# A Mamba mixer and a sparse feed-forward on one core: the out-projection in plain f32, and a new order of the scan and of the seam before it

## The chip, the core and the metric

The kernel runs on one core of a Trainium2 chip. A core has five engines with instruction queues of their own that meet only at semaphores: TensorE (PE: matmuls and transposes into PSUM; its weight loads are shown apart as PEld), VectorE (DVE), ScalarE (ACT), GpSimd (POOL) and SyncE (SP, which issues most DMAs here). The metric is the device time of one execution in microseconds (us).

## The reference

Input `x` is 2048 tokens of 512 features in f32. In the reference's terms:

```
h  = layernorm(x) * (1 + ca) + sa                 # shift, scale and gate rows come from silu(c) @ w_mod
zxbcdt = h @ in_proj_w.T                          # 512 -> z 1024, x 1024, B 128, C 128, dt 16
xBC = silu(causal conv over 4 tokens + bias);  dt = softplus(dt + dt_bias)
S_t = S_(t-1) * exp(dt*A) + dt * x B^T            # 16 heads of 64, state 128
y   = (C S + D_skip * x) * silu(z)
y   = y * rsqrt(mean(y*y) + eps) * norm_w
x   = x + ga * (y @ out_proj_w.T)                 # 1024 -> 512
h   = layernorm(x) * (1 + cb) + sb
x   = x + gb * (keep 2 of 4 (silu(h@w_gate) * (h@w_up)) @ w_down)
```

## The kernel before

Three stages follow each other, with a barrier of all engines between them.

**Project** (`project_stage`). Four blocks of 512 tokens. For each block PE makes 19 products of 128 output features (j = 0 the dt columns, 1 to 10 the x, B and C columns, 11 to 18 the z columns). A float32 operand is split into a high part in the format fp32r and a low rest, and `three_pass` (lines 74 to 82) multiplies high by high, high by low and low by high: three single-pass matmuls stand for one f32 product, 12 matmuls per j. ACT takes each product out of PSUM (`evacuate`), DVE convolves it (`convolve`, four instructions), ACT applies silu (`activate`), and SP stores it to DRAM (`xz_scratch`). Four PSUM banks turn over, so PE can run about three products ahead of ACT.

In the last block the decay tables are made as well. DVE and ACT compute dt by softplus in turns (`softplus_exponent`, `_ratio`, `_end`; ACT has the exponential and the logarithms); PE sums dt*A over the tokens of a chunk with three f32 matmuls after j = 14 (lines 789 to 791); DVE places sums and logarithms in two tables (`place_sums`), PE transposes them by quarters after j = 15 to 18 (`turn_table`), ACT keeps the high part (`high_table`), and DVE subtracts to get the low part (`low_table`). Between these stands the out-projection weight: it is loaded in pieces, multiplied by the norm weight and the gate (DVE, line 534), rounded to a high part (ACT, line 665), and the low part is subtracted by DVE for odd and POOL for even pieces. `turn_table` of one quarter waits for `low_table` of the one before. The three exponentials of decays (ACT, line 683) end the stage.

**Scan** (`scan_stage`). Sixteen chunks c of 128 tokens; each engine has one `body(c, ...)`, a loop of two chunks per turn. Around a chunk:

- PE: C times state (`off`, line 1291), the transposes of x1 of chunk c-2 (1283), decay segments (1247), C times B (1238), the chunk's own states from `xdl` (1305), `project_out` of chunk c-1 (24 single-pass matmuls by `three_pass`, lines 79 to 81, with the sum of squares, 1274, and the transposes of the next x, 1255, after the first 18), then y (1324, 1328).
- DVE: `yoff` (1060), the low part of y (`low_y`, 1105), masks (1046, 1054), the sum of squares over eight tiles (1109), the new state (1074), the mean square (1116), x1 = out * rms + x (`finish`, 1138) and its statistics (1122, 1125), then y = (y + skip) * silu(z) (`gate_y`, 1091 and 1099).
- ACT: the high part of y (`high_y`, 1196), exponentials (1158), the modulated g (1183), squares (1201), copies, and (x1 - mean)/deviation (`centre`, 1171).
- POOL: `invert_rms` (990), four small instructions for 1/deviation of x1 (`invert`, 976 to 985), `fade` (state times decay, 1005), `weigh_left` (`xdl`, 998), and the skip term D * x (`skip_part`, line 966), in this order.

**Feed-forward** (`ffn_stage`), 16 groups of matmuls; the change does not touch it.

## Time and profile before

| | us |
|---|---|
| median of 3 runs | 1152.82 (1152.75 to 1153.91) |
| the profiled execution, its own time | 1152.52 |
| its span | 1150.5 |
| PE busy in the span | 1048.1 (91%), 4886 matmuls |
| DVE busy | 797.8 (69%) |
| ACT busy | 403.8 (35%) |
| POOL busy | 200.0 (17%) |

The profiled execution took 2.0 us more than its span and stands 0.3 us under the median. Times of rows are microseconds from the start of the span. A row of a timeline gives start, length, engine (an engine's name with q is its queue), line and operation, output and inputs; the square brackets give how long the engine had stood idle before, and what released it. A matmul's own length covers its way through the array; from one start to the next is what it takes of PE. The granted clock is 1.00 for 2.4 GHz and 0.50 for 1.2 GHz.

### The profile page before, as it was taken

What the parts mean: (1) busy time and instruction counts of PE and PEld (TensorE: products, weight loads), DVE (VectorE), ACT (ScalarE), POOL (GpSimd) and SP (SyncE); (2) the same over time, 40 slices, a digit from 0 to 9 for tenths busy, and PEclk for the clock granted to TensorE, in tenths of its full rate; (3) what the DMA queues carried; (4) which work ended last, traced back from release to release, by engine and by line L of the source; (5) the groups of instructions that cost most, each with busy time, mean ns of one, the idle gap of its engine ahead of it and who ended that gap; (6) DMA issues with size and microseconds to landing.
All of it is one profiled execution on the core that took longest, in us unless ns stands there. A gap on an engine that the chain in (4) does not pass through costs nothing. (4 is left out here: it accounts for less than half of the span.)

```text
span 1150.5 us, 14799 instructions
## 1 busy us (share of the span) xinstructions
PE 1048.1 (91%) x4886; PEld 822.8 (72%) x4886; DVE 797.8 (69%) x1114; ACT 403.8 (35%) x681; POOL 200.0 (17%) x207
## 2 busy tenths in 40 slices
PE   5999999997688888888876899999999999999998
PEld 2767888875465666565655788888888888888886
DVE  4764948396488888889854566847576775847576
ACT  3442525245344443534333332313232232323221
POOL 1100000211346464645430000000000000000000
PEclk8999999999799999999987999999999999999999
DMA  5761333234334343334275020303135230302001
GB/s 186 228 205 43 106 96 109 64 101 128 123 101 133 100 132 107 131 117 132 91 229 210 19 74 0 109 0 109 35 110 184 70 112 0 109 0 91 0 1 74
DMA packets 74927, 114.25 MB, mean 99 GB/s; under 512 B 5201, under 2 KB 46161, under 8 KB 74897
## 3 DMA queue, kind: packets, MB, share of 16 engines
q1 hardware_dynamic: 65632, 87.66, 23.7%
q0 software_dynamic: 8544, 24.91, 6.8%
q10 hardware_dynamic: 720, 1.31, 0.4%
q8 instruction: 16, 0.26, 0.1%
q14 instruction: 15, 0.11, 0.0%
HBM read 78.20 MB, written 35.65 MB: 99 GB/s over the span
## 5 line engine op out<-in xcount | busy, mean ns | idle before, releaser
L79 PE MATMUL ps<-gT_h,gu_h 128*128 128x512 f32 x512 | 201.1, 393 | 10.3 <-DVE gu_l L1481 6.8
L80 PE MATMUL ps<-gT_l,gu_h 128*128 128x512 f32 x512 | 200.6, 392 | 0.0
L81 PE MATMUL ps<-gT_h,gu_l 128*128 128x512 f32 x512 | 200.4, 391 | 0.0
L1549 DVE TENSOR_TENSOR hid<-sg,ps 128x512 f32<-128x512 f32 x64 | 43.8, 686 | 144.1 <-PE ps L81 95.8
L79 PE MATMUL ps<-hT_h,win_h 128*128 128x512 f32 (+1 forms) x304 | 125.1, 411 | 7.0 <-ACT xraw L621 4.1
L80 PE MATMUL ps<-hT_l,win_h 128*128 128x512 f32 (+1 forms) x304 | 122.3, 402 | 0.0
L81 PE MATMUL ps<-hT_h,win_l 128*128 128x512 f32 (+1 forms) x304 | 121.1, 398 | 0.0
L79 PEld LDWEIGHTS ps<-gT_h,gu_h 128*128 128x128 f32 x512 | 97.0, 189 | 31.4 <-issue 7.1
L81 PEld LDWEIGHTS ps<-gT_h,gu_l 128*128 128x128 f32 x512 | 97.0, 189 | 20.3
L80 PEld LDWEIGHTS ps<-gT_l,gu_h 128*128 128x128 f32 x512 | 97.1, 190 | 20.1
L79 PE MATMUL ps<-dn_h,hs_h 128*128 128x512 f32 x256 | 100.0, 391 | 2.0 <-DVE hs_l L1531 2.0
L80 PE MATMUL ps<-dn_l,hs_h 128*128 128x512 f32 x256 | 99.6, 389 | 0.0
L81 PE MATMUL ps<-dn_h,hs_l 128*128 128x512 f32 x256 | 99.6, 389 | 0.0
L1467 ACT ACTIVATE hs_h<-hid 128x512 fp32r<-128x512 f32 x64 | 39.6, 630 | 169.1 <-DVE hid L1526 92.9
L1456 ACT ACTIVATE sg<-ps 128x512 f32<-128x512 f32 x64 | 38.0, 596 | 169.7 <-PE ps L81 169.6
L424 DVE SCALAR_TENSOR_TENSOR conv<-xraw,cw,conv 128x512 f32<-128x512 f32 x120 | 92.8, 773 | 4.2
L79 PEld LDWEIGHTS ps<-hT_h,win_h 128*128 128x128 f32 x304 | 58.7, 193 | 22.3 <-ACT xraw L621 5.0
L81 PEld LDWEIGHTS ps<-hT_h,win_l 128*128 128x128 f32 x304 | 58.2, 191 | 13.5
L80 PEld LDWEIGHTS ps<-hT_l,win_h 128*128 128x128 f32 x304 | 58.2, 191 | 13.0 <-issue 1.0
L1305 PE MATMUL ps<-xdl,btok 128*128 128x512 f32 x64 | 39.9, 756 | 29.0 <-POOL xdl L998 28.4
L1054 DVE SCALAR_TENSOR_TENSOR M<-M,cbm 128x512 f32<-128x512 f32 x64 | 59.1, 963 | 3.2 <-ACT M L1158 1.5
L79 PEld LDWEIGHTS ps<-dn_h,hs_h 128*128 128x128 f32 x256 | 48.0, 188 | 13.4 <-issue 2.0
(191 smaller groups left out, 1872.9 us busy)
## 6 DMA issues: line engine op xcount, KB each, us to landing
xz_scratch<-stage SPq DMA_DIRECT2D x72, 256.0 KB, 2.3
ffn_raw<-w_gu SPq DMA_DIRECT2D x32, 512.0 KB, 3.4
xz<-xz_scratch SPq DMA_DIRECT2D x16, 640.0 KB, 3.9
xz<-xz_scratch SPq DMA_DIRECT2D x16, 512.0 KB, 3.6
ffn_raw<-w_down SPq DMA_DIRECT2D x16, 512.0 KB, 4.3
win_raw<-w_in SPq DMA_DIRECT2D x8, 580.0 KB, 4.9
xblk<-x POOLq DMA_DIRECT2D x4, 1024.0 KB, 7.7
wm<-w_mod POOLq DMA_DIRECT2D x4, 1024.0 KB, 6.2
```

The source lines that it names most:

```text
L79: pe.matmul(out, lh, rh, start=(start and i == 0), stop=False)
L80: pe.matmul(out, lh, rl, start=False, stop=False)
L81: last = pe.matmul(out, ll, rh, start=False, stop=(stop and i == n - 1))
L424: dve.scalar_tensor_tensor(out=u, in0=xraw[:, t, k:k + TB], scalar=cw[:, t, k:k + 1], in1=u, op0=ALU.mult, op1=ALU.add).then_inc(sem("conv ...
L1054: dve.scalar_tensor_tensor(out=m, in0=m, scalar=HUGE, in1=cbm[:, :].unsqueeze(1).broadcast_to([P, 4, P]), op0=ALU.min, op1=ALU.mult).then_ ...
L1305: last = pe.matmul(pair[:, n, :], btok[:, :], xdl[:, n * 512:(n + 1) * 512], start=True, stop=True)
L1456: act.activation(sg[:, j % 2, :], gate_bank[j % 2], ACT.Silu).then_inc(sem("gate_silu"), 1)
L1467: act.activation(hs_h[:, j, :], hid[:, j, :], ACT.Copy).then_inc(sem("hs_high"), 1)
L1549: dve.tensor_tensor(hid[:, j, :], sg[:, j % 2, :], up_bank[j % 2], ALU.mult)\
```

## The change

The out-projection weight stays one f32 tile, loaded by one DMA before the last block and scaled in place there (`scale_weights`); `y_h`, `y_l`, `wo_h`, `wo_l` and all that made them are gone, and `project_out` is eight plain f32 matmuls. In the last block, softplus stands right after the first convolution (DVE) and after j = 2 (ACT), the sums after j = 5, the table quarters after j = 8, 9, 10 and 12, with their high and low parts made before the transposes, so that ACT only copies them; silu of the convolutions lags by 5 products instead of 3. In the scan, the skip term moves from POOL to ACT as eight instructions into a doubled tile, POOL's `fade` and `weigh_left` come ahead of `invert`, and the sum of squares becomes three additions.

The project stage, cut:

```diff
-        self.wo_h = sb("wo_h", [P, CT, D], F32R)
-        self.wo_h_at = nc.sbuf_top
-        self.wo_l = sb("wo_l", [P, CT, D], F32R)
-        self.wo_l_at = nc.sbuf_top
+        self.wo = sb("wo", [P, CT, D])
+        self.wo_at = nc.sbuf_top
+        self.spare = sb("spare", [P, CT, D])
+        self.spare_at = nc.sbuf_top
...
                 pool.wait_ge(sem("win_low"), NWP)
-                pool.wait_ge(sem("dt_turned"), NB + 1)
+                pool.wait_ge(sem("mod_product"), 6)
...
-                pool.wait_ge(sem("product_ready"), (NB - 1) * NJ + 1)
-                for t in range(3):
-                    pool.dma_start(wo_raw[:, t, :], w_out[t]).then_inc(sem("wo_first"), 16)
...
+                pool.dma_start(wo_f[:, :, :], w_out.rearrange("t p d -> p t d")).then_inc(sem("wo_loaded"), 16)
...
+                    dve.tensor_copy(by_row_r[:, :, 0:NCH], sums.rearrange("p c h -> p h c")).then_inc(sem("sums_high"), 1)
...
+                    dve.tensor_tensor(d, ln, turn_bank[0][:, 0:NC], ALU.subtract).then_inc(sem("sums_high"), 1)
+                    dve.wait_ge(sem("sums_high"), 1)
+                    dve.tensor_tensor(by_row[:, :, 32:32 + NCH], sums.rearrange("p c h -> p h c"),
+                                      by_row_r[:, :, 0:NCH].bitcast(F32), ALU.subtract).then_inc(sem("rows_placed"), 1)
...
+                    dve.tensor_copy(by_col_r[:, :, NH:2 * NH], rest).then_inc(sem("sums_high"), 1)
                     ends = turn_bank[0][:, NC:2 * NC]
-                    dve.tensor_tensor(ends, ends, ln, ALU.add).then_inc(sem("sums_placed"), 1)
...
+                    dve.tensor_tensor(ends, ends, ln, ALU.add).then_inc(sem("ends_ready"), 1)
+                    dve.wait_ge(sem("sums_high"), 3)
+                    dve.tensor_tensor(by_col[:, :, 32 + NH:32 + 2 * NH], rest, by_col_r[:, :, NH:2 * NH].bitcast(F32),
+                                      ALU.subtract).then_inc(sem("cols_placed"), 1)
...
+                def scale_weights():
+
+                    dve.wait_ge(sem("wo_loaded"), 16)
+                    dve.wait_ge(sem("mod_row"), 6)
...
+                        ins = dve.scalar_tensor_tensor(out=wo_f[:, t, :], in0=wo_f[:, t, :], scalar=nw[:, t:t + 1],
+                                                       in1=modrow[:, 2, :], op0=ALU.mult, op1=ALU.mult)
+                    ins.then_inc(sem("wo_scaled"), 1)
...
                         convolve(b, t)
-                        if t == 2:
+                        if has_next and t == 2:
                             add_dt_bias(b)
...
-                        if not has_next and t in (3, 5, 7):
-                            (softplus_exponent, softplus_ratio, softplus_end)[(3, 5, 7).index(t)]()
-                    keep_tail(b)
+                        if not has_next and t == 0:
+                            add_dt_bias(b)
+                            softplus_exponent()
+                            softplus_ratio()
+                            softplus_end()
+                        if not has_next and t == 2:
+                            place_sums()
                     if has_next:
+                        keep_tail(b)
                         split(b + 1, 3, slot)
...
+                scale_weights()
                 block_body(NB - 1, False, None)
-                weights_out()
...
+                def keep_table(q):
...
+                        act.activation(flat[:, half * 512:(half + 1) * 512], table_bank[q % 2][half], ACT.Copy)\
+                           .then_inc(sem("table_kept"), 1)
...
+                def softplus_logs():
+
+                    act.activation(arow[:, :], alog[:, :], ACT.Exp)
+                    act.wait_ge(sem("dt_neg"), 1)
+                    act.activation(e, na, ACT.Exp).then_inc(sem("dt_exp"), 1)
+                    act.wait_ge(sem("dt_one"), 1)
+                    act.activation(ln, t1, ACT.Ln).then_inc(sem("dt_ln"), 1)
+                    act.wait_ge(sem("dt_floored"), 1)
+                    act.activation(ln, t1, ACT.Ln).then_inc(sem("dt_logged"), 1)
...
+                def decays():
+
+                    act.wait_ge(sem("sums_ready"), 1)
+                    act.wait_ge(sem("ends_ready"), 1)
...
+                    lag = 3 if has_next else 5
                     for j in range(NJ):
                         evacuate(b, j)
-                        if 3 <= j < 3 + NXBC:
-                            activate(b, j - 3)
+                        if not has_next and j == 2:
+                            softplus_logs()
+                        if lag <= j < lag + NXBC:
+                            activate(b, j - lag)
...
+                            decays()
+                        if not has_next and j in (9, 10, 11, 13):
+                            keep_table((9, 10, 11, 13).index(j))
...
+                    pe.wait_ge(sem(("rows_placed", "cols_placed")[q // 2]), 1)
                     if q == 0:
-                        pe.wait_ge(sem("sums_placed"), 1)
-                    else:
-                        pe.wait_ge(sem("table_low"), q)
+                        pe.wait_ge(sem("dt_kept"), NB)
+                    if q == 1:
+                        pe.wait_ge(sem("decays_made"), 3)
+                    if q >= 2:
+                        pe.wait_ge(sem("table_kept"), 2 * q - 2)
...
-                        if not has_next and j == 14:
+                        if not has_next and j == 5:
...
-                        if not has_next and j >= 15:
-                            turn_table(j - 15)
+                        if not has_next and j in (8, 9, 10, 12):
+                            turn_table((8, 9, 10, 12).index(j))
```

The scan stage, cut:

```diff
-                        invert(c - 1, 1 - r)
                     if nxt:
                         fade(c + 1)
                         weigh_left(c + 1, 1 - r)
+                    if prev:
+                        invert(c - 1, 1 - r)
                     if isinstance(c, int) and c == NCH - 2:
                         for k in range(2):
                             pool.wait_ge(sem(f"g_stored{k}"), 32 + 32 * (NCH // 4))
...
-                        pool.wait_ge(sem("gated"), c + 1)
-                        skip_part(c + 1, 1 - r)
 
...
                 weigh_left(0, 0)
...
-                fade(0)
                 over_chunks(pool, body)
...
-                        low_y(c - 1)
                     if nxt:
...
+                                dve.wait_ge(sem("out_ready"), c)
                             dve.wait_ge(sem(f"z_loaded{r}"), turn(c, r) * 16 + 16)
...
+                    for level, n in enumerate((CT // 2, CT // 4)):
+                        dve.tensor_tensor(ysq[:, 0:n, :], ysq[:, 0:n, :], ysq[:, n:2 * n, :], ALU.add)\
+                           .then_inc(sem("squares_step"), 1)
+                        dve.wait_ge(sem("squares_step"), c * 2 + level + 1)
+                    dve.tensor_tensor(ysum[:, :], ysq[:, 0, :], ysq[:, 1, :], ALU.add)\
                        .then_inc(sem("squares_summed"), 1)
...
+
+                    act.wait_ge(sem(f"xbc_loaded{r}"), turn(c, r) * 16 + 16)
+                    if not (isinstance(c, int) and c <= 1):
+                        act.wait_ge(sem("gated"), c - 1)
+                    for t in range(CT):
+                        last = act.activation(dx[:, r, t, :], xz[:, r, t, :], ACT.Copy, scale=mx.dskip[:, t:t + 1])
+                    last.then_inc(sem("dx_made"), 1)
 
...
                     act.wait_ge(sem("gated"), c + 1)
-                    if not (isinstance(c, int) and c == 0):
-                        act.wait_ge(sem("out_ready"), c)
-                    act.activation(y_h[:, :, :], y[:, :, :], ACT.Copy).then_inc(sem("y_high"), 1)
-
...
@@ -1214,6 +1172,7 @@
                     if prev2:
                         high_g(c - 2, r)
                     if nxt:
+                        skip_part(c + 1, 1 - r)
                         keep_x(c + 1, 1 - r)
                         keep_b(c + 1)
                     if prev:
...
-                    parts = [(y_h[:, t, :], y_l[:, t, :], mx.wo_h[:, t, :], mx.wo_l[:, t, :]) for t in range(CT)]
-                    three_pass(pe, out_bank, parts[:6], stop=False)
+                    pe.wait_ge(sem("gated"), c + 1)
+                    for t in range(6):
+                        pe.matmul(out_bank, y[:, t, :], mx.wo[:, t, :], start=(t == 0), stop=False)
                     pe.wait_ge(sem("squares_summed"), c + 1)
...
+                    for t in range(6, CT):
+                        last = pe.matmul(out_bank, y[:, t, :], mx.wo[:, t, :], start=False, stop=(t == CT - 1))
+                    last.then_inc(sem("out_ready"), 1)
 
```

ACT in the last block of the project stage, before, from the evacuations of j = 1 to 3 on (`xraw<-ps` is an evacuation, `stage<-conv` a silu, `steps` the softplus values):

```order
L618 ACTIVATE dtT<-ps 128x512 [waits dt_turned,product_ready]
L621 ACTIVATE xraw<-ps 128x512 [waits tail_kept,product_ready] x3
L642 ACTIVATE stage<-conv 128x512 [waits stored0,conv_step]
L621 ACTIVATE xraw<-ps 128x512 [waits tail_kept,product_ready]
L642 ACTIVATE stage<-conv 128x512 [waits stored1,conv_step]
L621 ACTIVATE xraw<-ps 128x512 [waits tail_kept,product_ready]
L642 ACTIVATE stage<-conv 128x512 [waits stored2,conv_step]
```

The same place now:

```order
L586 ACTIVATE dtT<-ps 128x512 [waits dt_turned,product_ready]
L589 ACTIVATE xraw<-ps 128x512 [waits tail_kept,product_ready] x2
L608 ACT_TABLE_LOAD
L608 ACTIVATE arow<-alog 128x16
L610 ACTIVATE steps<-steps 128x256 [waits dt_neg]
L612 ACT_TABLE_LOAD
L612 ACTIVATE steps<-steps 128x256 [waits dt_one]
L614 ACTIVATE steps<-steps 128x256 [waits dt_floored]
L589 ACTIVATE xraw<-ps 128x512 [waits tail_kept,product_ready] x3
L629 ACT_TABLE_LOAD [waits stored0]
L629 ACTIVATE stage<-conv 128x512 [waits conv_step]
```

The evacuation of j = 3 now stands behind all three of softplus's ACT steps, the last of which waits for DVE's `dt_floored`.

POOL in the scan's loop from a chunk's `invert_rms` on, before (rows of ISA and REGISTER_ALU count loops and wait):

```order
L990 TENSOR_TENSOR rms<-rms,neghalf 128x1 [waits rms_step]
L975 ISA
L976 TENSOR_TENSOR rstd_s<-mv_s,eps 128x1 [waits x1_step]
L978 ISA
L979 TENSOR_TENSOR offset<-zero,mv_s 128x1 [waits x1_rstd]
L981 REGISTER_ALU
L982 TENSOR_TENSOR rstd_s<-rstd_s,neghalf 128x1 [waits x1_rstd]
L984 REGISTER_ALU
L985 TENSOR_TENSOR offset<-offset,rstd_s 128x1 [waits x1_rstd]
L1005 ISA [waits state_made]
L1005 TENSOR_TENSOR faded<-state,decays 128x1024
L998 ISA [waits states_ready,x_kept]
```

and now:

```order
L953 TENSOR_TENSOR rms<-rms,neghalf 128x1 [waits rms_step]
L968 ISA [waits state_made]
L968 TENSOR_TENSOR faded<-state,decays 128x1024
L961 ISA [waits states_ready,x_kept]
L961 TENSOR_TENSOR xdl<-xtok,left 128x1024
L938 ISA
L939 TENSOR_TENSOR rstd_s<-mv_s,eps 128x1 [waits x1_step]
L941 ISA
L942 TENSOR_TENSOR offset<-zero,mv_s 128x1 [waits x1_rstd]
```

`faded` and `xdl` now stand ahead of the wait for x1's statistics (`x1_step`), and the small instructions of `invert` behind them.

## Rows read from the trace of the kernel before

**Rows 1.** Stretches: length, PE, PEld, DVE, ACT, POOL busy (instructions), granted clock, DMA.
```profile
250.40:291.20 40.80, 26.02 (x112) 20.12 (x110) 29.18 (x45) 25.08 (x39) 5.15 (x5) 0.87 0.39 110
291.20:333.10 41.90, 34.66 (x179) 23.44 (x179) 26.04 (x35) 12.91 (x21) 18.13 (x18) 0.84 0.37 126
333.10:575.20 242.10, 205.44 (x1207) 149.80 (x1205) 208.68 (x248) 104.38 (x182) 130.11 (x117) 0.96 0.36 117
575.20:611.80 36.60, 21.59 (x104) 15.75 (x104) 17.18 (x24) 11.70 (x22) 11.15 (x16) 0.82 0.64 206
611.80:1150.50 538.70, 527.47 (x2304) 434.68 (x2304) 353.72 (x496) 151.46 (x231) 8.36 (x11) 0.99 0.20 68
```
**Rows 2.** Waits in the steady scan, 333.1 to 575.2: total, times, longest.
```profile
PE ps L1305 <- POOL xdl L998: 25.8, 13, 2.1
```
**Rows 3.** Timeline of one chunk of the scan, first half.
```profile
428.37 1.95 PE L1305 MATMUL ps<-xdl,btok 128*128 128x512 f32 x4 [2.06 <-POOL xdl L998]
...
431.10 0.39 PE L81 MATMUL ps<-wo_h,y_l 128*128 128x512 f32 x1
...
431.33 0.40 PE L79 MATMUL ps<-wo_h,y_h 128*128 128x512 f32 x1
...
432.23 1.98 DVE L1109 TENSOR_REDUCE ysum<-ysq 128x128 f32<-128x1024 f32 x1
```
**Rows 4.** Timeline of the same chunk, second half, to the next chunk's states.
```profile
436.69 0.94 POOL L990 TENSOR_TENSOR rms<-rms,neghalf 128x1 f32<-128x1 f32 x1 [4.93 <-DVE rms L1116]
...
439.13 0.75 DVE L1138 SCALAR_TENSOR_TENSOR x<-ps,rms,xres 128x512 f32<-128x512 f32 x1 [1.93 <-PE ps L81]
...
440.91 0.19 POOL L976 TENSOR_TENSOR rstd_s<-mv_s,eps 128x1 f32<-128x1 f32 x1 [3.29 <-DVE mv_s L1125]
...
441.87 0.69 DVE L1099 TENSOR_TENSOR y<-dx,xz 128x512 f32<-128x512 f32 x1
...
442.44 0.19 PEld L1291 LDWEIGHTS ps<-state,xz 128*128 128x128 f32 x1 [0.24 <-issue]
...
442.57 1.90 POOL L1005 TENSOR_TENSOR faded<-state,decays 128x1024 f32<-128x1024 f32 x1
442.65 0.81 ACT L1171 ACTIVATE xn_s<-x,offset,rstd_s 128x512 f32<-128x512 f32 x1 [3.13 <-POOL offset L985]
442.87 0.19 PEld L1291 LDWEIGHTS ps<-state,xz 128*128 128x128 f32 x1 [0.24 <-issue]
443.20 1.82 DVE L1099 TENSOR_TENSOR y<-dx,xz 128x512 f32<-128x512 f32 x1
443.51 0.57 PEld L1283 LDWEIGHTS ps<-ident,xn_s 128*128 128x128 f32 x4 [0.46 <-ACT xn_s L1171]
...
444.40 0.42 PEld L1238 LDWEIGHTS ps<-xz 128*128 128x128 f32 x2
444.43 2.35 POOL L998 TENSOR_TENSOR xdl<-xtok,left 128x1024 f32<-128x1024 f32 x1
...
446.92 0.67 PE L1305 MATMUL ps<-xdl,btok 128*128 128x512 f32 x1 [1.91 <-POOL xdl L998]
```
**Rows 5.** DVE's waits from 150 to 222: total, times, longest.
```profile
DVE conv L420 <- ACT xraw L621: 30.4, 2, 16.6
```
**Rows 6.** Instructions on `steps` in two stretches: length, DVE, ACT busy, clock, DMA.
```profile
243.80:247.60 3.80, 3.48 (x6) 0.00 (x0) 1.00 0.12 35
253.10:255.70 2.60, 1.98 (x5) 0.00 (x0) 0.60 0.02 4
```
**Rows 7.** Timeline around the seam: PE's last block, then the scan's first instruction.
```profile
253.40 0.61 PE L79 MATMUL ps<-hT_h,win_h 128*128 128x512 f32 x1 [2.76 <-ACT xraw L621]
...
277.09 1.58 PE L767 MATMUL ps<-ident,by_col 128*128 128x128 f32 x8 [2.63 <-DVE seg_rows L516]
...
291.18 0.10 POOL L1030 MEMSET zero<- 128x1 f32 x1 [4.87 <-POOLq L281]
```
**Rows 8.** The page on the stores of the project stage: KB each, us to landing.
```profile
xz_scratch<-stage SPq DMA_DIRECT2D x72, 256.0 KB, 2.3
```

More of the change, by code:

```diff
@@ L149, in build @@
             project_stage(nc, sem, sb, ps, x, w_in, w_out, conv_w, conv_b, dt_bias, a_log, d_skip, norm_w, c, w_mod,
-                          xz_dram, ident, upto, after, keep_low, ones, neghalf, eps, modrow, modcol, dt, mx,
+                          xz_dram, ident, upto, after, ones, neghalf, eps, modrow, modcol, dt, mx,
                           over, g_at)
@@ L506, in place_sums @@
-                    ends = turn_bank[0][:, NC:2 * NC]
-                    dve.tensor_tensor(ends, ends, ln, ALU.add).then_inc(sem("sums_placed"), 1)
-                def low_table(q):
-                    table, blocks = quarters[q]
-                    dve.wait_ge(sem("table_high"), q * 2 + 2)
-                    rows = table[32:64, blocks, :].rearrange("p b t -> p (b t)")
-                    for half in range(2):
-                        part = rows[:, half * 512:(half + 1) * 512]
-                        ins = dve.tensor_tensor(part, ps[32:64, 6 + half, :], part, ALU.subtract)
-                    ins.then_inc(sem("table_low"), 1)
@@ L634, in high_table @@
                     for half in range(2):
-                        act.activation(flat[:, half * 512:(half + 1) * 512], ps[:, 6 + half, :], ACT.Copy,
-                                       scale=keep_low[:, q // 2:q // 2 + 1]).then_inc(sem("table_high"), 1)
+                        act.activation(flat[:, half * 512:(half + 1) * 512], table_bank[q % 2][half], ACT.Copy)\
[11 more added lines that the diff above has]
+                    act.wait_ge(sem("ends_ready"), 1)
+                    for dst, src in ((mx.grown.rearrange("p c h -> p (c h)"), turn_bank[0][:, 0:NC]),
+                                     (mx.left[:, :, :].rearrange("p c h -> p (c h)"), turn_bank[0][:, NC:2 * NC]),
+                                     (mx.whole.rearrange("p c h -> p (c h)"), turn_bank[1][:, 0:NC])):
+                        act.activation(dst, src, ACT.Exp).then_inc(sem("decays_made"), 1)
                 def activate(b, t):
@@ L792, in block_body @@
                               .then_inc(sem("sums_ready"), 1)
-                        if not has_next and j >= 15:
-                            turn_table(j - 15)
+                        if not has_next and j in (8, 9, 10, 12):
+                            turn_table((8, 9, 10, 12).index(j))
                     if first:
@@ L1087, in gate_y @@
                         tiles = slice(half * CT // 2, (half + 1) * CT // 2)
-                        part = dx[:, tiles, :]
+                        part = dx[:, r, tiles, :]
                         dve.wait_ge(sem("y_summed"), c * 2 + half + 1)
@@ L1144, in _ @@
                 over_chunks(dve, body)
-                low_y(NCH - 1)
                 sum_squares(NCH - 1)
@@ L1203, in body @@
                 def body(c, r, prev, prev2, nxt):
-                    if prev:
-                        high_y(c - 1)
                     if nxt:
@@ L1224, in _ @@
                 keep_b(0)
+                skip_part(0, 0)
                 over_chunks(act, body)
-                high_y(NCH - 1)
                 square_y(NCH - 1)
@@ L1276, in project_out @@
                         turn_x(c + 2, r)
-                    three_pass(pe, out_bank, parts[6:], start=False).then_inc(sem("out_ready"), 1)
+                    for t in range(6, CT):
+                        last = pe.matmul(out_bank, y[:, t, :], mx.wo[:, t, :], start=False, stop=(t == CT - 1))
+                    last.then_inc(sem("out_ready"), 1)
                 def turn_x1(c, r):
```

117 lines of the change are left out of this document (20 added, 97 removed).

## Prediction

> **What bounds the kernel now.** I read the busy time by stretch first, then the waits inside the scan, then one chunk of its timeline from one `states` matmul to the next, then the seam. The stretches [rows 1] show where PE is not full: of the 40.8 us of the seam (250.4 to 291.2) it works 26.0, of the 242.1 us of the steady scan 205.4. In the feed-forward it works 527.5 of 538.7, and the change doesn't touch that. The steady stretch holds 13 chunks, 242.1 / 13 = 18.62 us each.
>
> In the scan PE waits for `xdl` of POOL 13 times, 25.8 us in all, 1.98 a chunk [rows 2]. Followed around one chunk [rows 3, 4], the loop closes through POOL: states at 428.37, PE until DVE takes the finished out-projection at 439.13 (10.76 us), x1 and its statistics until POOL starts at 440.91 (1.78), the small instructions of `invert` until 442.57 (1.66), `fade` until 444.43 (1.86), `xdl` and the handover until the next states at 446.92 (2.49). The sum is 18.55, the period itself. Nothing else needs to be as long as that: DVE also stands idle 1.93 before x1 [rows 4].
>
> In the seam PE stops 2.76 us for an evacuation that ACT has put behind a silu, and later 2.63 us before a table quarter [rows 7]; behind PE the last low parts and exponentials run on until the scan's first instruction at 291.18.
>
> **The scan, part by part.** Out-projection on PE: a single-pass matmul takes 0.23 us from start to start (431.10 to 431.33 [rows 3]), so 24 take 5.5. A plain f32 matmul of the same shape is two records, 0.43 us apart (442.44 to 442.87 [rows 4]), so eight take 6.9. This part alone costs PE 1.3 us a chunk. Is PE then the bound? Its busy time is 205.4 / 13 = 15.8 a chunk at a clock of 0.96 [rows 1], about 15.2 at full clock; with 1.3 more, 16.5. The change can therefore not bring the chunk under some 16.3 to 16.5.
>
> Order on POOL: `fade` and `xdl` leave the loop that runs through x1. What is late next is the loop through the sum of squares, because POOL's `invert` now stands behind `fade` and `xdl`, which stand behind `invert_rms`. From one states to the next it is: states four passes of 0.43 (1.72), two segments of 0.23 (0.46), six f32 matmuls (5.16), the sum of squares and the handover through DVE to POOL (about 0.6, an estimate, since in rows 4 DVE was late for another reason), `invert_rms` 0.94, `fade` 1.86, `xdl` 1.90 (taken at the length of `fade`, an instruction of the same shape; its row has 2.35), `invert` and handover 1.74 (440.91 to 442.65), `centre` 0.86 (442.65 to 443.51), transposes, segments and C times B 1.31 (443.51 to 444.40 and 0.42) [rows 4]. Sum 16.55. The third chain, PE's y, the gating on DVE and `yoff`, comes out at about the same place: out-projection ready at 10.1, y at 13.3, two pairs of gating instructions until some 15.2, `yoff` 1.2 after that. I take 16.6 a chunk, 2.0 less than now: 13 x 2.02 = 26.3 us. Bounds: 16.3 (PE's work alone) gives 30, 17.6 (a rival below) gives 13.
>
> What lies beside it: `high_y` and `low_y` go, the reduction of 1.98 us [rows 3] becomes three additions of 512, 256 and 128 elements (the gating multiply of 512 took 0.69 [rows 4], so about 1.4 in all), and POOL's `dx` is no longer in DVE's way. All of it is DVE time off the chains above; I count nothing for it but that DVE keeps up. The skip term's eight ACT instructions are not in the trace; by `centre`, four times as wide and 0.81 long, they cost between 0.2 and 0.5 each, 1.6 to 4 us a chunk. ACT is busy 104.4 of 242.1 us [rows 1]; they stand after the second exponentials and before the copy of x, which waits for PE's transposes late in the chunk, so up to some 3.5 us are hidden and the excess would delay `xdl`. I take nothing.
>
> The first chunks (291.2 to 333.1) have no full loop: one f32 out-projection more (+1.3), against an unstalled gating instruction and an earlier new state. I take -0.5, between -2 and +1.5. The end (575.2 to 611.8): the last out-projection no longer waits for the two parts of y (about -2), but this stretch runs partly at the lower clock (0.82 on average [rows 1]); there, where every pass takes twice as long, eight f32 matmuls cost up to 3.4 more than 24 single passes. I take 0, between -2.3 and +3.
>
> **The seam.** The weights' DMA and eight scalings move ahead of the last block: DVE stands idle there 30.4 us in two pieces, one of 16.6 [rows 5]; eight instructions of about 0.75 fit. POOL's blanking of the tables moves into the other piece. Both cost nothing; without that cover the scalings would cost 6 us. Softplus: DVE's three first steps about 1 us, ACT's exponential, then the ratio 3.5 and the end 2.0 [rows 6] with handovers, some 7.8 us after PE turned dt. PE meanwhile has j = 3, 4 and 5 to do, 3 x 12 x 0.23 = 8.3 us, into the three banks that are free although ACT, inside softplus, evacuates nothing. So PE should reach the sums just as they may start; what softplus is longer than that, PE waits. Queued behind ACT's waits are the evacuations of j = 3 to 5; they are done while the sums run.
>
> PE's end then follows from its work. At 250.6 it had finished 13 products (253.40 less the wait of 2.76 [rows 7]). Add sums of six passes of half the columns (1.3), four table quarters of 8 transposes (about 1.1 each, 4.4), 0.5 for small stalls, and six products of 2.78 (16.7): 273.5. The last evacuation 0.6, its store 2.3 [rows 8] and the issue 0.4, the barrier 0.3: 277.1 in place of 291.2. Gain 14.1. Bounds: 17 with quarters at 0.85 and no stalls, 8 if ACT's table loads and waits stall PE as they did.
>
> The work at the start is the same but for four small POOL instructions, which I count at nothing.
>
> **Sum.** 14.1 + 26.3 + 0.5 = 40.9 off the profiled execution's 1152.5, which is 0.3 under the median of the runs: 1111.6.
>
> **Rivals.** (1) *The statistics wait for POOL.* VectorE and POOL hold each other up: the gating multiply takes 0.69 in one place and 1.82 beside `fade` [rows 4]. `bn_stats` of x1 would now fall into `xdl`, and no row shows it beside a POOL instruction. If it waits for `xdl`'s end (about 12.5 after states, in place of 10.9), `invert` starts 1.0 later and a chunk takes 17.6: 13 x 1.02 = 13.3, with the rest 1124.6. For it speaks the 1.82, against it that the multiply reads two tiles in SBUF and `bn_stats` one. The Trainium skill, page "SBUF — State Buffer", section "Who interferes with whom", says that a VectorE instruction with at most one SBUF input, outside the two-port modes, does not contend with GpSimd, and names copies, casts and tensor_scalar for those modes. By that rule this rival falls and 1111.6 stands; no run here shows it for statistics. (2) *Half of the seam.* ACT's three changes of tables and its waits for DVE stall PE again at j = 6 to 9: gain 7, 1119. (3) *PE alone.* `invert_rms` unhindered and shorter handovers leave PE's work as the bound, 16.2 to 16.3: 1106. (4) *Slower, through the clock.* The plain f32 passes cost 0.86 each if PE runs them at 1.2 GHz. If every chunk's out-projection ran there, a chunk would take 16.6 + 6.9 = 23.5 and the kernel 1152.5 - 14.6 + 13 x 4.9 = 1202; it is slower than before from 19.8 a chunk. For it: the scan's clock is 0.96 and not 1, and the wait for `xdl` lies right before the out-projection. Against it: that wait goes, and where PE hardly waits, in the feed-forward, the clock is 0.99 [rows 1]. (5) *Nothing comes of it*: another wait holds 18.6 a chunk and the stage still ends with its slowest engine, 1152.
>
> **How the numbers follow.** The forecast of 1111.6 (1107 to 1118 around it) has 0.5; rival 1 0.18, rival 2 0.12, rival 3 0.12, rival 4 0.05, rival 5 0.03. Leaving out the last two and the ends of the others, the range is 1103 to 1127. A difference of 0.2%, about 2.3 us, is what a measurement can tell from none: faster 0.92, same 0.03, slower 0.05.
>
> **What would show it.** Two f32 records of 0.43 for each out-projection matmul, 16 in a chunk; states to states about 16.6, PE's wait for `xdl` gone and in its place a short one for `centre` or none; POOL's `invert` starting right behind `xdl`. `bn_stats` of 0.7 shows rival 1 wrong, one of 2 us shows it right. In the seam the sums near 231, no stall above 1 us, the scan's first instruction near 277. The prediction is wrong if chunks stay above 18, or if PE's passes in them are 0.86 apart.

## The result: 1111.1 us, and the profile after

The changed kernel takes 1111.11 us in the median of four runs (1109.52 to 1111.87), the kernel before 1152.78. The ratio is 0.9636, with a 95% interval of 0.962 to 0.9653. The forecast was 1111.6.

These are the stretches of the profiled execution after, cut at the same places of the program as those of before [rows 1]: seam, first chunks, 13 steady chunks, end of the scan, feed-forward. Columns: PE, PEld, DVE, ACT and POOL busy, the granted clock, the share of the DMA engines, GB/s.

```profile
250.40:275.80 25.40, 21.84 (x99) 17.52 (x97) 8.91 (x14) 8.81 (x16) 0.00 (x0) 0.97 0.47 135
275.80:318.60 42.80, 35.90 (x167) 22.27 (x168) 22.44 (x37) 20.20 (x45) 13.57 (x17) 0.82 0.35 123
318.60:534.98 216.38, 212.72 (x1104) 124.59 (x1102) 150.03 (x260) 121.34 (x273) 83.59 (x103) 1.00 0.38 131
534.98:571.40 36.42, 24.14 (x92) 12.28 (x92) 13.30 (x25) 9.97 (x20) 7.06 (x14) 0.81 0.62 204
571.40:1110.10 538.70, 526.94 (x2304) 434.47 (x2304) 353.78 (x496) 151.49 (x231) 8.36 (x11) 0.99 0.20 68
```

The seam is 25.4 us long instead of 40.8, the steady scan 216.4 instead of 242.1 (16.64 a chunk for 18.62), and the other three stretches are what they were within 1 us. In the steady scan PE is now busy for 212.7 of 216.4 us, at a clock of 1.00 instead of 0.96.

The waits of the steady stretch after, the lines that answer to [rows 2] (in all, how often, the longest):

```profile
POOL rms L953 <- DVE rms L1073: 129.2, 13, 10.5
...
PE ps L1266 <- DVE yoff L1019: 2.0, 7, 0.3
...
PE ps L1244 <- ACT xn_s L1136: 1.6, 6, 0.3
```

PE's wait for `xdl` (25.8 us before) is gone. What is left is a wait of up to 0.3 us for `yoff` in one chunk and for `centre` (`xn_s`) in the next. POOL now stands idle some 10 us of each chunk, until the mean square comes.

One chunk of the timeline after, against [rows 3, 4] (start, duration, engine, line, and in brackets the idle time before it):

```profile
386.53 1.98 PE L1266 MATMUL ps<-xdl,btok 128*128 128x512 f32 x4
...
388.81 5.41 PE L1231 MATMUL ps<-wo,y 128*128 128x512 f32 x12
...
391.04 2.46 ACT L1123 ACTIVATE dx<-xz,dskip 128x128 f32<-128x128 f32 x8
...
394.62 0.93 POOL L953 TENSOR_TENSOR rms<-rms,neghalf 128x1 f32<-128x1 f32 x1 [9.39 <-DVE rms L1073]
...
395.31 1.02 ACT L1129 ACTIVATE xtok<-ps 128x1024 f32<-128x1024 f32 x1 [1.80 <-PE ps L1214]
...
395.53 1.89 POOL L968 TENSOR_TENSOR faded<-state,decays 128x1024 f32<-128x1024 f32 x1
...
397.39 1.89 POOL L961 TENSOR_TENSOR xdl<-xtok,left 128x1024 f32<-128x1024 f32 x1
...
398.16 0.69 DVE L1079 BATCH_NORM_STATS2 stats_s<-x 128x6 f32<-128x512 f32 x1
...
399.25 0.18 POOL L939 TENSOR_TENSOR rstd_s<-mv_s,eps 128x1 f32<-128x1 f32 x1
...
400.73 0.81 ACT L1136 ACTIVATE xn_s<-x,offset,rstd_s 128x512 f32<-128x512 f32 x1 [3.31 <-POOL offset L948]
...
403.22 0.70 PE L1266 MATMUL ps<-xdl,btok 128*128 128x512 f32 x1 [0.28 <-DVE yoff L1019]
```

The loop through the sum of squares runs from the states at 386.53 over six f32 matmuls in 12 records, `invert_rms`, `fade`, `xdl`, `invert` right behind it and `centre` to the next states at 403.22. It comes to 16.4 us; the last 0.28 are a wait for `yoff`, the end of the chain through the gating, which is as long here. In the next chunk PE waits for `centre`. `bn_stats` lies wholly inside `xdl` and takes 0.69.

The end of the seam, in place of [rows 7]: the sums on PE start 0.17 us behind the end of dA (230.96), and 272.28 is the last evacuation.

```profile
230.54 0.42 DVE L477 SCALAR_TENSOR_TENSOR dA<-dt,arow 128x256 f32<-128x256 f32 x1
...
231.13 0.59 PE L760 MATMUL ps<-dA,upto 128*128 128x256 f32 x2
```

```profile
272.28 0.60 ACT L594 ACTIVATE stage<-ps 128x512 f32<-128x512 f32 x1 [2.18 <-PE ps L81]
...
275.84 0.09 POOL L990 MEMSET zero<- 128x1 f32 x1 [112.88 <-POOLq L282]
```

### The profile page after: what moved, and what is told of

It reads as the page before. It is cut to its first block and busy times, and to the rows that moved or that the text cites. A ratio compares the mean times of both kernels' runs of the same rounds, so it can differ in the third digit from the quotient of the medians.

```text
span 1110.1 us, 14640 instructions
## 1 busy us (share of the span) xinstructions
PE 1054.3 (95%) x4758; PEld 790.6 (71%) x4758; DVE 714.6 (64%) x1118; ACT 418.1 (38%) x784; POOL 136.0 (12%) x181
## 5 line engine op out<-in xcount | busy, mean ns | idle before, releaser
L411 DVE SCALAR_TENSOR_TENSOR conv<-xraw,cw,conv 128x512 f32<-128x512 f32 x120 | 90.2, 752 | 4.2
L1231 PE MATMUL ps<-wo,y 128*128 128x512 f32 x192 | 88.2, 610 | 2.3 <-ACT g L1148 2.3
L1231 PEld LDWEIGHTS ps<-wo,y 128*128 128x128 f32 x192 | 36.8, 195 | 45.3 <-issue 40.1
```

The lines of the kernel that those rows point to most:

```text
L411: dve.scalar_tensor_tensor(out=u, in0=xraw[:, t, k:k + TB], scalar=cw[:, t, k:k + 1], in1=u, op0=ALU.mult, op1=ALU.add).then_inc(sem("conv ...
L1231: pe.matmul(out_bank, y[:, t, :], mx.wo[:, t, :], start=(t == 0), stop=False)
```

## The experiments

The ratios below are to the kernel before, which ran beside each; the changed kernel's own is 0.9636.

**e1, POOL's order undone.** In the changed kernel `invert` goes ahead of `fade` and `weigh_left` again.

```diff
+                    if prev:
+                        invert(c - 1, 1 - r)
                     if nxt:
                         fade(c + 1)
                         weigh_left(c + 1, 1 - r)
-                    if prev:
-                        invert(c - 1, 1 - r)
```

> The changed kernel with one thing undone: in a scan chunk POOL does `invert` (the deviation of x1) ahead of `fade` and `weigh_left` again; plain f32 projection, ACT's skip term and the seam stay as changed. Theory A (POOL's order is what shortened the chunk: x1 stood in front of xdl): the chain states, 8 matmuls, x1 .75, bn_stats and bn_aggr about 1, invert 1.74, fade 1.89, xdl 1.89 is 18.1 to 18.4 us from states to states, against 16.64 in the changed kernel, so +1.5 to +1.8 us on some 14 chunks: 1131 to 1136 us, and PE waits for POOL's xdl again in nearly every chunk, about 1.5 us each. Theory B (the leaner DVE and the f32 projection shortened it, the order is indifferent): 16.6 to 16.8 us a chunk, 1110 to 1114 us, no such wait.

Measured: 1149.38 us, ratio 0.997 (0.9959 to 0.9981). More than the gain of the steady scan is gone, 38 us and not the 20 to 25 expected. Two chunks of its stretches, from `yoff` to `yoff`, tell why:

```profile
436.47:454.80 18.33, 16.35 (x86) 9.65 (x85) 12.88 (x22) 9.64 (x23) 7.09 (x9) 1.00 0.35 122
454.80:474.64 19.84, 17.86 (x85) 10.40 (x85) 12.79 (x22) 9.31 (x22) 7.26 (x9) 0.91 0.32 112
```

The chunk at full clock takes 18.33, as A worked out. PE's wait for `xdl` is back, 25.7 us in 13 chunks as in the kernel before. It lies ahead of the states and the f32 passes, and in 6 of the 8 chunks from 318 to 475 the granted clock falls for a part of the chunk (0.91 on average). Those take 19.8 to 20.3.

```profile
PE ps L1266 <- POOL xdl L961: 25.7, 13, 2.1
```

B falls. A's order, wait and full-clock chunk hold, but its time does not: that a wait also costs clock was missing in it.

**e2, the order alone.** The kernel before, with only POOL's order changed (the same edit the other way round).

> The kernel before with one thing done: POOL does `fade` and `weigh_left` ahead of `invert`; three passes over high and low parts, POOL's skip term, the single sum of squares of 1.98 us and the old seam stay. Theory A (POOL's order carries the scan's gain, the f32 projection and the moved skip term next to nothing): 16.7 to 17.2 us a chunk against 18.62 before, -1.4 to -1.9 on some 14 chunks, 1126 to 1134 us against 1152.8. Theory B (the order helps only with POOL and DVE relieved of the skip term and of the low part of y): 17.8 us a chunk or more, 1140 to 1153 us. Under A the PE's wait for xdl, 25.8 us over 13 chunks before, falls under 5 us.

Measured: 1125.78 us, ratio 0.9764 (0.9749 to 0.9778), below the range of A. A chunk takes 16.28 to 16.60 us at full clock, this one 16.60:

```profile
350.26:366.86 16.60, 15.26 (x96) 11.21 (x95) 13.93 (x20) 8.03 (x15) 8.89 (x9) 1.00 0.36 116
```

Among its waits there is none for `xdl`. So this one edit of three lines brings 27 us, more than the 25 by which the scan of the changed kernel is shorter: all the rest of the change in the scan, taken together, brings nothing. In the kernel before, six of the 13 steady chunks also ran at a mean clock of 0.91; here all 13 run at 1.00.

**e3, three passes in the new order.** The changed kernel with high and low parts of y and the weight, split from the weight that is already scaled.

```diff
+                for t in range(CT):
+                    dve.wait_ge(sem("wo_high"), t + 1)
+                    dve.tensor_tensor(mx.wo_l[:, t, :], wo_f[:, t, :], mx.wo_h[:, t, :], ALU.subtract)
...
-                    for t in range(6):
-                        pe.matmul(out_bank, y[:, t, :], mx.wo[:, t, :], start=(t == 0), stop=False)
+                    three_pass(pe, out_bank, parts[:6], stop=False)
```

> The changed kernel with the out-projection in three single passes over high and low parts again (24 matmuls for 8; ACT makes y_h, DVE y_l, and the weight is split once at the end of the last block by 8 ACT copies and 8 DVE subtractions). Theory A (three chains of equal length bound the chunk, so 1.3 us less of PE's work is hardly seen): 16.2 to 16.6 us a chunk, DVE's chain through skip, gating and yoff being next, -0.1 to -0.4 on 14 chunks, and 0 to +3 us at the seam: 1106 to 1113 us. Theory B (PE alone is the bound): 15.3 us a chunk, -18, with the seam 1093 to 1097 us. Theory C (the plain f32 projection is what made the gain: it frees DVE of low_y and ACT of y_h): 17.5 us a chunk or more, 1124 us or more.

Measured: 1096.50 us, ratio 0.9508 (0.9495 to 0.9521): 14.6 us faster than the changed kernel. The time lies in B's range, at its upper end, though by e4 not for B's reason, with a chunk of 15.7 instead of 15.3; A had 16.2 to 16.6, and C is wrong in its sign. The plain f32 projection is a loss. Why, this run can't tell: it shortens PE's work and also the loop through the sum of squares, in which six of the eight products stand. e4 parts the two. A chunk has 15.13 to 15.25 us of PE's work; it ends later because DVE goes with hardly a pause from x1, which needs the finished projection, through gating to `yoff`:

```profile
348.57:364.25 15.68, 15.13 (x95) 11.11 (x94) 12.54 (x21) 10.28 (x22) 6.07 (x8) 1.00 0.42 148
```

```profile
391.04 0.75 DVE L1111 SCALAR_TENSOR_TENSOR x<-ps,rms,xres 128x512 f32<-128x512 f32 x1 [2.15 <-PE ps L81]
...
396.99 0.70 PE L1289 MATMUL ps<-xdl,btok 128*128 128x512 f32 x1 [0.30 <-DVE yoff L1029]
```

The split of the weight at the end of the last block costs nothing there: the first `yoff` comes at 287.63, and in the changed kernel at 287.72.

**e4, less of PE's work.** The changed kernel without its last two f32 matmuls in a chunk; it leaves tiles 6 and 7 of y out of the sum.

```diff
...
-                    for t in range(6, CT):
-                        last = pe.matmul(out_bank, y[:, t, :], mx.wo[:, t, :], start=False, stop=(t == CT - 1))
-                    last.then_inc(sem("out_ready"), 1)
```

> The changed kernel without the last two of the eight matmuls of the out-projection in each chunk (tiles 6 and 7 of y are left out of the sum), those after the sum of squares, so that PE has 1.72 us less to do a chunk while the chain over states, six matmuls, the sum of squares, invert_rms, fade, xdl, invert, centre and the transposes keeps its length. Theory A (that chain, 16.55 us, stands right behind PE's work): 16.5 us a chunk, -0.1 to -0.2 each, with the first chunks and the end 1105 to 1109 us. Theory B (PE alone bounds the chunk, the chains have room): 15.0 us a chunk, -1.7 on some 15 chunks, 1084 to 1088 us.

Measured: 1113.13 us, ratio 0.9656 (0.9643 to 0.967), not faster than the changed kernel. Two chunks, and PE's wait in the stretch of 13:

```profile
387.13:403.86 16.73, 14.71 (x81) 8.79 (x81) 12.09 (x22) 9.23 (x21) 6.62 (x9) 1.00 0.37 131
...
454.17:472.34 18.17, 16.16 (x81) 9.88 (x81) 12.10 (x21) 9.36 (x21) 6.61 (x9) 0.91 0.35 120
```

```profile
PE ps L1242 <- ACT xn_s L1136: 26.2, 13, 2.0
```

At full clock a chunk still takes 16.7 us, though PE has only 14.7 to do: it waits 2.0 for `centre` instead. This is the length of the loop through the sum of squares, measured by itself: A's mechanism holds and PE alone was not the bound. In 3 of the 9 chunks from 317 to 472 the granted clock fell (0.91 on average), and they took 18.2 to 18.3; with them the time lies above A's 1105 to 1109.

**e5, the seam alone.** The old scan, with three passes, behind the new project stage.

> The scan of the kernel before, word for word (POOL's old order, three passes, POOL's skip term, the single sum of squares), behind the changed project stage; the weight is split for it at the end of the last block by 8 ACT copies and 8 DVE subtractions. Theory A (seam and scan add up): the first scan instruction comes 15 us earlier, near 276, as in the changed kernel, a chunk takes 18.62 us as before, and the time is 1136 to 1139 us. Theory B (part of what the earlier seam gives is paid back in the scan, because its first loads of xz wait for stores that are still under way or the first chunks run at the lower clock): the first chunks are longer by 3 us or more, 1140 to 1146 us.

Measured: 1137.75 us, ratio 0.9873 (0.9858 to 0.9888), 14.5 us below its own reference. Seam and scan add up, as A said. Its chunks take 18.5 to 18.7.

**e6, softplus and tables in their old places.**

```diff
-                        if not has_next and j == 5:
+                        if not has_next and j == 14:
...
-                        if not has_next and j in (8, 9, 10, 12):
-                            turn_table((8, 9, 10, 12).index(j))
+                        if not has_next and j >= 15:
+                            turn_table(j - 15)
```

> The changed kernel with softplus, sums and tables back in the places that they had in the kernel before (softplus on DVE behind the convolutions 3, 5 and 7, sums on PE at projection 14, the four tables at 15 to 18, the decays with the first table); no weight is split. Theory A (the seam's 15 us came mostly from the weight split and the table's low parts that no longer stand behind the last projection; the tables only need to be out of the last 3 us): PE turns the last table behind its last projection, ACT keeps it 2 us later, the first scan instruction comes 2 to 5 us later than 275.8, 1113 to 1116 us. Theory B (the early softplus gave most of it): 10 to 15 us later, 1121 to 1126 us.

Measured: 1111.67 us, ratio 0.9644 (0.9629 to 0.9659), no difference from the changed kernel that can be told. The last table is kept at 273.72 and the scan starts at 276.39, 0.55 later than before this edit:

```profile
273.72 1.08 ACT L600 ACTIVATE seg_cols<-ps 128x512 fp32r<-128x512 f32 x2 [0.28 <-PE ps L733]
276.39 1.28 ACT L1109 ACT_TABLE_LOAD   x1 [1.58 <-PEq L282]
```

A is the nearer one, and even its 2 to 5 us are too much. So the 15 us of the seam are not owed to the early softplus. By e3 and e5 they are not owed to dropping the weight split either, if it is fed from a weight that is loaded and scaled ahead of the block. In the kernel before the split's pieces and the four tables' low parts stood between each other on DVE and ACT, each waiting for the other engine; the tables came 4.5 to 6.5 us apart (266.13, 270.58, 277.09, 283.57). Two rows of the kernel before show the two waits of one turn:

```profile
273.93 0.63 ACT L665 ACTIVATE wo_h<-conv 128x512 fp32r<-128x512 f32 x1 [1.95 <-DVE conv L534]
...
275.75 1.28 DVE L516 TENSOR_TENSOR seg_rows<-ps,seg_rows 32x512 fp32r<-32x512 f32 x2 [1.85 <-ACT seg_rows L635]
```

That interleaving is what is left as the cause, together with the three exponentials of decays. These end the stage in the kernel before, 2.2 us with their table load (288.69 to 290.92); in e6 they stand with the first table, which was not their old place, though the expectation says so. Neither was put back by itself, so this is shown by exclusion only.

**e7, the skip term on POOL.** One multiply of 128x1024 into the doubled dx, at the end of POOL's chunk.

```diff
+                    pool.tensor_tensor(dx[:, r, :, :], xz[:, r, 0:CT, :],
+                                       mx.dskip[:, :].unsqueeze(2).broadcast_to([P, CT, P]),
+                                       ALU.mult).then_inc(sem("dx_made"), 1)
```

> The changed kernel with the skip term on POOL again (one multiply of 128x1024 at the end of POOL's chunk, behind `invert`, into the doubled dx) in place of ACT's eight instructions. Theory A (POOL has 9 us of idle time a chunk, and dx is wanted a chunk later, so the place is indifferent): 16.6 to 16.7 us a chunk, 1110 to 1113 us. Theory B (POOL's multiply runs beside DVE's multiplies by z and stretches one of them from 0.69 to 1.82 us, as in the kernel before, and the chain over gating, yoff and states stands only 0.3 us behind PE): 17.2 to 17.7 us a chunk, +0.6 to +1.1 on some 14 chunks, 1119 to 1126 us.

Measured: 1118.89 us, ratio 0.9705 (0.969 to 0.972), 7.8 us slower than the changed kernel. Chunks take 16.6 and 17.8 in turn. In a long one:

```profile
369.37 1.89 POOL L937 TENSOR_TENSOR dx<-xz,dskip 128x1024 f32<-128x1024 f32 x1
...
370.00 1.81 DVE L1068 TENSOR_TENSOR y<-dx,xz 128x512 f32<-128x512 f32 x1
...
373.00 1.55 PE L1267 MATMUL ps<-xdl,btok 128*128 128x512 f32 x3 [1.34 <-DVE yoff L1031]
```

POOL's multiply starts first, DVE's second multiply by z beside it takes 1.81 instead of 0.69, and PE waits 1.34 for `yoff`. In the chunk after it POOL's multiply starts at 387.53, when DVE's last one has already begun (387.46); there all of DVE's take 0.69, and POOL's takes 2.38 for 1.89. B's mechanism holds, but only in every second chunk, so that the time stays just under its range.

**e8, PE kept busy at the scan's start**, in the three-pass kernel.

```diff
                     elif nxt:
+                        keep_busy(12)
                         turn_x(c + 1, 1 - r)
...
+                keep_busy(2)
+                segments(0, 0, (0, 1))
+                keep_busy(2)
+                segments(0, 0, (2, 3))
```

> The kernel with three passes in the new order (1096.5 us) and 20 single-pass matmuls of 512 columns more on PE whose result nobody reads: 8 among the first instructions of the scan, and 12 in the 3.4 us of chunk 0 in which PE waits for the new state. Theory A (the first chunks lose time to the granted clock, 0.5 from 276 to 288 and again from 294 to 298, which falls because PE idles ahead of it): the clock is 1.00 from 294 on and rises earlier than 288, and the first yoff to the third comes 1 to 4 us earlier: 1092.5 to 1095.5 us. Theory B (the lower clock lies beside waits for xz, DVE and ACT and costs nothing): within 0.5 us of 1096.5, or later by the 1 to 2 us that the extra matmuls stand in front of the real ones.

Measured: 1092.10 us, ratio 0.9477 (0.9464 to 0.949). This is the fastest version, 19 us below the changed kernel. The stretches of the three-pass kernel, and below them those of this one:

```profile
284.00:288.00 4.00, 4.00 (x7) 1.98 (x8) 0.41 (x2) 2.58 (x10) 2.14 (x2) 0.59 0.26 101
...
292.00:296.00 4.00, 1.66 (x8) 1.66 (x9) 2.28 (x3) 2.57 (x9) 1.63 (x1) 0.76 0.00 0
```

```profile
284.00:288.00 4.00, 2.90 (x11) 1.60 (x9) 3.79 (x5) 1.98 (x6) 1.31 (x2) 1.00 0.68 222
...
292.00:296.00 4.00, 4.00 (x50) 3.65 (x49) 1.03 (x2) 1.22 (x3) 3.70 (x3) 1.00 0.00 0
```

The clock is 1.00 from 280 on. The first `yoff` comes at 285.09 instead of 287.63, and the second 12.63 us later instead of 14.16: 4.1 of the measured 4.4 us. A holds for the start. For the second gap, 1.5 of the 4.1, it is open: in e1 and e10 PE has the same gap without extra matmuls (2.99 and 2.98), the clock stays at 1.00 behind it, and the second `yoff` comes 12.95 and 12.81 us after the first.

**e9, the skip term on POOL in the three-pass kernel** (the edit of e7).

> The kernel with three passes in the new order (1096.5 us) with the skip term on POOL, as one multiply at the end of POOL's chunk. Theory A (in the three-pass kernel the chain over x1, gating, yoff and states is the bound itself, 15.7 us, and POOL's multiply delays it by as much or more than the 0.5 us a chunk that it cost in the changed kernel): 16.2 to 16.8 us a chunk, 1103 to 1112 us. Theory B (the shorter out-projection leaves POOL room for it): 15.7 to 15.9 us a chunk, 1096 to 1099 us.

Measured: 1116.50 us, ratio 0.9683 (0.9667 to 0.9699), 20 us more than e3 and more than A allowed. Here POOL meets the gating in every chunk, and a chunk takes 16.9:

```profile
383.62 1.90 POOL L947 TENSOR_TENSOR dx<-xz,dskip 128x1024 f32<-128x1024 f32 x1
...
384.13 1.93 DVE L1080 TENSOR_TENSOR y<-dx,xz 128x512 f32<-128x512 f32 x1
...
387.25 1.98 PE L1290 MATMUL ps<-xdl,btok 128*128 128x512 f32 x4 [1.33 <-DVE yoff L1041]
```

In e2 the same multiply on POOL does no such harm: there dx is single, so POOL waits until the gating is over (19.0 us in 13 chunks). The double dx is what lets the two meet, if the multiply is not on ACT.

**e10, one reduction for the sum of squares in the three-pass kernel.**

```diff
-                    for level, n in enumerate((CT // 2, CT // 4)):
...
+                    dve.tensor_reduce(ysum[:, :], ysq[:, :, :].rearrange("p t l -> p l t"), AX.X, ALU.add)\
```

> The kernel with three passes in the new order (1096.5 us) with the sum of squares as one reduction of 1.98 us again, in place of three additions of 1.44 us together. Theory A (DVE makes the new state behind it, state ends 0.2 us behind PE's sum of squares and so holds PE's transposes of x): 0.5 us more a chunk, 16.2 us, 1102 to 1105 us. Theory B (it disappears in DVE's idle time, 20% of the chunk): within 1 us of 1096.5.

Measured: 1103.27 us, ratio 0.9572 (0.9556 to 0.9588), 6.8 us more than e3. A holds: the new state is late, and PE waits for it.

```profile
386.04 2.01 DVE L1078 TENSOR_REDUCE ysum<-ysq 128x128 f32<-128x1024 f32 x1 [0.40 <-ACT ysq L1179]
...
389.18 1.20 DVE L1043 TENSOR_TENSOR state<-faded,ps 128x1024 f32<-128x1024 f32 x1
...
390.44 0.77 PE L1235 MATMUL ps<-ident,xz 128*128 128x128 f32 x5 [0.74 <-DVE state L1043]
```

**e11, the new state ahead of the mask** in the kernel of e8.

```diff
-                    if nxt:
-                        mask_decay(c + 1, 1 - r, (2, 3))
...
                     dve.tensor_tensor(state[:, :], faded[:, :], pair_flat, ALU.add).then_inc(sem("state_made"), 1)
+                    if nxt:
+                        mask_decay(c + 1, 1 - r, (2, 3))
```

> The kernel with three passes and the extra PE work at the scan's start (1092.1 us), with DVE's new state ahead of the second pair of multiplies by the mask instead of behind it, so that it is ready 1.3 us earlier. Theory A (PE's transposes of x still wait 0.2 us for the state in each chunk, and the chain over x1, gating and yoff starts from them): 0.2 us less a chunk, 15.5 us, 1088.5 to 1090.5 us. Theory B (PE's own 15.2 us and the wait of 0.3 us for yoff bound the chunk, and the 0.2 us go into that wait): within 1 us of 1092.1.

Measured: 1093.92 us, ratio 0.9492 (0.9478 to 0.9505), no gain. PE's wait for the state is gone, but PE then waits for `centre`, 0.95 and 0.42 in turns, and the chunks take 16.1 and 15.6:

```profile
376.18 0.66 PE L1272 MATMUL ps<-ident,xn_s 128*128 128x128 f32 x4 [0.95 <-ACT xn_s L1153]
...
391.75 0.66 PE L1272 MATMUL ps<-ident,xn_s 128*128 128x128 f32 x4 [0.41 <-ACT xn_s L1153]
```

Neither theory named that wait; of B only the missing gain came true.

## Why the forecast was right, and where it was not

- **The seam.** Forecast 14.1, measured 15.3 (first scan instruction at 275.84 instead of 291.18), and 14.5 for e5 by the runs. The sums came at 231.13, as worked out, with no stall over 0.4 us behind them. PE was through at 272.2 rather than 273.5: a table quarter takes 0.79 of PE from one start to the next (240.77 to 241.56), where the working took the 1.1 of a record's own length, and hardly a stall came; from there to the scan it was 3.6, as taken. The working priced PE's new sequence and needed no cause for the old length. What it spent most care on, whether softplus gets between PE and its sums, is worth 0.6 us at most by e6. Scaling of the weight and blanking were hidden, as forecast.
- **POOL's order.** The step is right, and by e2 it carries the gain of the scan. By the loop through the sum of squares I had 16.55; e4 shows it at 16.7 to 16.8 where PE has room, 0.1 more than the changed kernel's whole chunk of 16.64, so that leaving out the two matmuls has moved a little in it. Over 13 chunks the forecast was 26.3, measured 25.7.
- **PE alone as the bound (rival 3).** Wrong by e4. PE's work (212.7 / 13 = 16.4) and the loop are of one length in this kernel, so its profile doesn't show which is the bound; it needed a kernel with 1.72 us less on PE.
- **The f32 projection.** Its price, 1.3 us of PE a chunk, is right: records 0.43 apart, 5.41 us for twelve. What I did not draw from it: six of the eight stand in the new loop, so the loop grew by about 1.0 (5.16 for the 4.1 of 18 passes of 0.23), and three passes in the new order would have been faster. e3 shows 0.9 a chunk, 14.6 us in all, lost.
- **DVE's relief, counted at nothing.** The working put DVE's time off its chains. The chunk that it followed says otherwise: in the 10.76 us from states to x1, PE waits 1.48 for the new state, which DVE makes behind the reduction of 1.98 and the masks:

```profile
436.59 1.09 PE L1255 MATMUL ps<-ident,xz 128*128 128x128 f32 x8 [1.48 <-DVE state L1074]
```

In sign and size the relief depends on the bound. In the changed kernel the skip term's place is worth 7.8 us (e7); with three passes it is worth 20 (e9), and the additions 6.8 (e10). My zero for ACT's eight instructions was right, and their estimate too: 2.46 us a chunk, in front of a wait for the transposes of x. That the move was needed to keep POOL out of the gating was only half seen (POOL's dx "no longer in DVE's way").

- **Statistics beside `xdl` (rival 1).** `bn_stats` takes 0.69 there, so the rival falls. The rule by which it was weighed, in the Trainium skill, page "SBUF — State Buffer", section "Who interferes with whom", agrees: at most one input in SBUF, no contention. The same section of the Trainium skill says that a VectorE instruction with two inputs in SBUF does contend with a GpSimd instruction that reads SBUF, and that issue order decides who blocks; e7 and e9 agree, 1.81 and 1.93 us for 0.69 where POOL's started first.
- **The first chunks.** The one term with the wrong sign: -0.5 forecast, +0.9 measured (42.8 for 41.9). It is the clock in chunk 0, which takes 14.26 from `yoff` to `yoff` for 12.96 before. PE has nothing to do from 291.4 to 294.4, and then runs at 0.50. The kernel before has the same gap of 2.98 and runs on at 1.00, so its trace gave no sign of this; the same eight transposes take 1.10 there and 1.58 after. What decides it no run shows. Below, the row before and the row after:

```profile
309.93 1.10 PE L1255 MATMUL ps<-ident,xz 128*128 128x128 f32 x8 [2.98 <-DVE state L1074]
```

```profile
294.43 1.58 PE L1214 MATMUL ps<-ident,xz 128*128 128x128 f32 x8 [2.98 <-DVE state L1031]
```

- **Slower through the clock (rival 4).** It did not come, because the wait for `xdl` went; in e1, where that wait is back, the clock falls. But the mechanism is real, and cheaper than its price of 4.9 a chunk: 1.4 to 1.9 in the chunks of e1 and e4 that it hit.
- **The end.** Forecast 0, measured -0.2 (36.4 for 36.6).

So the terms of the sum came out within 1.5 us each. That the sum came out within 0.5 is partly luck: the seam gave 1.2 more than forecast, and the first chunks took 1.4 longer. Behind it the change hides a gain and a loss of about equal size: by e5 and e2 seam and order bring 14.5 and 27.2, together 41.7, which is all of it. If these two add up, as e5 suggests, the moved skip term and the three additions bring another 14.6 (from there to e3), and the f32 projection takes 14.6 away again. The forecast needed neither, since it summed the new loop as it stands.

## What to carry to other kernels

When the wait that ends last is for an engine that has just done something else first, try the order on that engine alone; here three lines brought 27 of 42 us. Where several chains end within a few tenths of each other, the profile doesn't tell which is the bound: take work away from one and look whether the period moves. And price an added instruction on the loop that will be the bound after the change, not on the one that is the bound before.

## What the runs showed of the hardware

- A wait of 2 us per chunk on PE can cost nearly its own length again through the granted clock. Behind the wait for `xdl` in e1 and in the kernel before, and behind the wait for `centre` in e4, it fell to its lower level, 1.2 GHz, for a part of many chunks and in others not, so that equal chunks took 16.7 or 18.2 us (e4), 18.3 or 19.8 (e1). What decides between them no run shows. In the kernel before, chunks took 18.6 either way. There a chunk at full clock has a second wait, up to 1.5 us for the new state, in 7 of the 13 chunks; in the other six PE's slower work fills it, and the kernel loses nothing. Taking work off PE made the kernel of e4 no faster. Rows of the kernel before: two chunks (cut 18.60 apart), the two us behind the wait for `xdl` in the second (columns: PE busy, clock, DMA share, GB/s), and the wait for the state:

```profile
426.20:444.80 18.60, 15.05 (x94) 11.27 (x93) 16.08 (x20) 7.98 (x14) 10.15 (x10) 1.00 0.38 120
444.80:463.40 18.60, 16.69 (x95) 12.21 (x94) 15.95 (x20) 8.09 (x14) 9.93 (x10) 0.91 0.37 120
```

```profile
448.00:450.00 2.00, 2.00 (x5) 0.55 0.07 29
```

```profile
PE ps L1255 <- DVE state L1074: 10.3, 7, 1.5
```

- Matmuls that nobody reads, put where PE would idle, gave 4.4 us (e8). Some 2.5 of it come at the scan's start, where the clock rose before 280 instead of after 287; the 1.5 behind the second gap other runs had without them.
- The plain f32 matmul of 128x128 by 512 columns takes 0.86 us at full clock, 3.7 times the single pass of 0.23. The Trainium skill, page "FP8 and Floating Point Precision", section "TensorE Precision Notes", gives four passes for it, and the rows bear that out. Three single passes over high and low parts are therefore shorter by 0.17 a product, where the engines that make the parts have time.
